# Exponentials over 1536 and 2048 columns, with the three score slots in one PSUM tensor

### What does this kernel compute?

```python
def attention(hidden, ctx, mask):            # hidden = layernorm(x)
    q = (hidden @ Wq.T + bq).reshape(B, N, 16, 16).transpose(0, 2, 1, 3)
    k = (ctx @ Wk.T + bk).reshape(B, T, 16, 16).transpose(0, 2, 1, 3)
    v = (ctx @ Wv.T + bv).reshape(B, T, 16, 16).transpose(0, 2, 1, 3)
    attn = softmax(einsum('bhnd,bhtd->bhnt', q, k) / 4 + mask, axis=-1)
    return einsum('bhnt,bhtd->bhnd', attn, v).transpose(0, 2, 1, 3).reshape(B, N, C) @ Wo.T + bo

def ffn(x):                                  # bw = mean|w| * sign(w), by row
    return gelu(x @ bw1.T + b1) @ bw2.T + b2

x = x + attention(layernorm(x), ctx, mask)
x = x + ffn(layernorm(x))
```

### What does the change do?

The three slots, formerly PSUM tensors of their own, become neighbours in one tensor of 6 x 512 columns. Slots are counted from the start of each visit (e mod 16 mod 3), so that the first score tile of every visit goes to slot 0. Of the 16 tiles of a visit, tiles 0 to 5 are read by four exponentials over 1536 columns (one and a half tiles each), tiles 6 and 7 by one over 2048, tiles 10 and 11 by one over 2048, and tiles 8, 9 and 12 to 15 by one over 1024 each. An exponential waits for every tile that it touches. The feed-forward layer and the q projection use other slots than before (0, 1 and 2 for what was in 2, 0 and 1).

```diff
-        slot = [es.enter_context(nc.psum_tensor(f"slot{i}", [P, 2 * S], F32)) for i in range(3)]
+        slots = es.enter_context(nc.psum_tensor("slots", [P, 6 * S], F32))
+        slot = [slots[:, i * 2 * S:(i + 1) * 2 * S] for i in range(3)]
...
         def up_bank(m):
-            return half_slot(2 if m % 4 < 2 else 0, m % 2)
+            return half_slot(0 if m % 4 < 2 else 1, m % 2)
...
-                if e >= 3:
+                to = slot[e % GS % 3]
+                if e % GS >= 3:
                     pe.wait_ge(exp_done, SLOTS * n + (e - 2))
-                elif e == 0 and not (isinstance(n, int) and n == 0):
-                    pe.wait_ge(exp_done, SLOTS * n)
+                elif e % GS == 0 and not (isinstance(n, int) and n == 0 and e == 0):
+                    pe.wait_ge(exp_done, SLOTS * n + e)
                 for a in range(2):
-                    last = nc.tensor.matmul(slot[e % 3][:, a * S:(a + 1) * S],
+                    last = nc.tensor.matmul(to[:, a * S:(a + 1) * S],
...
-            def down(p, m, to=(half_slot(1, 0), half_slot(1, 1))):
+            def down(p, m, to=(half_slot(2, 0), half_slot(2, 1))):
...
+            def exp_of(n, e, at, width, frees):
+                act.wait_ge(slot_ready, SLOTS * n + e + (at + width + 2 * S - 1) // (2 * S))
+                r = e % GS
+                if r in (10, 11):
+                    act.wait_ge(step_done, STEPS * n + (KC - 1) * (e // GS) + 2)
+                start, to = r % 3 * 2 * S + at, e % 8 * 2 * S + at
+                nc.scalar.activation(probs[:].rearrange("p e n -> p (e n)")[:, to:to + width], slots[:, start:start + width],
+                                     ACT.Exp, scale=SCALE).then_inc(exp_done, frees)
+
             def exps(n, first, end):
-                for e in range(first, end):
-                    act.wait_ge(slot_ready, SLOTS * n + e + 1)
-                    if e in (10, 11, 26, 27, 42, 43, 58, 59):
-                        act.wait_ge(step_done, STEPS * n + (KC - 1) * (e // GS) + (e % GS - 8) // 2 + 1)
-                    nc.scalar.activation(probs[:, e % 8, :], slot[e % 3][:], ACT.Exp, scale=SCALE).then_inc(exp_done, 1)
+                e = first
+                while e < end:
+                    r = e % GS
+                    if r in (0, 3):
+                        exp_of(n, e, 0, 3 * S, 1)
+                        exp_of(n, e, 3 * S, 3 * S, 2)
+                        e += 3
+                    elif r in (6, 10):
+                        exp_of(n, e, 0, 4 * S, 2)
+                        e += 2
+                    else:
+                        exp_of(n, e, 0, 2 * S, 1)
+                        e += 1
+                assert e == end
```

More of the change, by code:

```diff
@@ L491, in iteration @@
                     for c in range(CT):
-                        transpose_y(c, half_slot(2, c))
+                        transpose_y(c, half_slot(0, c))
                 if not last:
                     pe.wait_ge(exp_done, SLOTS * n + 43)
-                    project_q(1, half_slot(0, 0))
+                    project_q(1, half_slot(1, 0))
                     pe.wait_ge(q_lo, 2 * n + 3)
@@ L747, in iteration @@
                 if first:
-                    exps(n, 0, 4)
+                    exps(n, 0, 3)
                     act.wait_ge(w2_used, 1)
-                    exps(n, 4, 41)
+                    exps(n, 3, 41)
                 else:
@@ L758, in iteration @@
                     for c in range(CT):
-                        split_y(p, c, half_slot(2, c))
+                        split_y(p, c, half_slot(0, c))
                 if not last:
-                    q_high(n + 1, 1, half_slot(0, 0))
+                    q_high(n + 1, 1, half_slot(1, 0))
                     k_high(n + 1, 0, bank[1])
@@ L823, in _ @@
                     for c in range(CT):
-                        split_y(b, c, half_slot(2, c))
+                        split_y(b, c, half_slot(0, c))
                     for m in range(HC):
@@ L991, in split_h, with output @@
                                         ).then_inc(h_split, 1)
-            def output(b, src=(half_slot(1, 0), half_slot(1, 1)), through=xn2, res=y):
+            def output(b, src=(half_slot(2, 0), half_slot(2, 1)), through=xn2, res=y):
                 dve.wait_ge(f_ready, b + 1)
@@ L1095, in iteration @@
                     for c in range(CT):
-                        split_y(p, c, half_slot(2, c))
+                        split_y(p, c, half_slot(0, c))
                 if not last:
-                    q_low(n + 1, 1, half_slot(0, 0))
+                    q_low(n + 1, 1, half_slot(1, 0))
                     k_low(n + 1, 0, bank[1])
```

### What did one profiled run look like?

One profiled execution on the slowest core, in us unless ns is written; L12 is line 12 of the kernel. 1 busy time (PEld: TensorE's weight loads), 2 busy tenths in 40 slices (PEclk: granted clock), 3 DMA queues, 4 the chain that ended last, 5 costly groups with the idle time before them and its releaser, 6 DMA issues.

```text
span 801.8 us, 13486 instructions
## 1 busy us (share of the span) xinstructions
PE 743.9 (93%) x4578; PEld 375.2 (47%) x4578; DVE 471.9 (59%) x952; ACT 591.9 (74%) x663; POOL 16.5 (2%) x21
## 2 busy tenths in 40 slices
PE   6588899999999999999999999999999999988886
PEld 3433344364434734456443644347344564433575
DVE  4441376357844677256763578446772566727776
ACT  2288688967888678885889678886789858889421
POOL 0000000000000000000000000000000000000000
PEclk9799999999999999999999999999999999999988
DMA  7786389334880379514792349703794146930100
GB/s 238 140 196 158 70 172 188 98 54 123 176 175 26 52 175 186 136 26 108 148 182 85 52 124 185 162 26 52 177 189 105 26 127 127 178 93 1 53 27 29
DMA packets 42702, 93.15 MB, mean 116 GB/s; under 512 B 11056, under 2 KB 23856, under 8 KB 39472
## 3 DMA queue, kind: packets, MB, share of 16 engines
q1 hardware_dynamic: 42672, 92.78, 52.6%
HBM read 38.21 MB, written 4.19 MB: 53 GB/s over the span
## 4 chain that ended last, share of the span: by engine, by line
issue 95%; PE 3%; DVE 1%; POOL 0%; POOLq 0%; DVEq 0%
PE bank L384 1%; PE slot L373 1%; PE slot L384 0%; POOL rstd L282 0%; DVE h_parts L990 0%; DVE ctx_s L996 0%; DVE xn L996 0%; DVE ctx_s L1007 0%; POOLq L284 0%; DVE ctx_s L859 0%; PE bank L329 0%; DVE h_parts L988 0%; DVE xn L1007 0%; POOLq L282 0%; DVE flag L1187 0%
## 5 line engine op out<-in xcount | busy, mean ns | idle before, releaser
L733 ACT ACTIVATE probs<-slot 128x1024 f32<-128x1024 f32 x512 | 487.7, 1027 | 88.6 <-PE slot L349 68.4
L360 PE MATMUL bank<-probs,v_aug 128*32 128x512 f32 x2048 | 239.6, 597 | 0.0
L349 PE MATMUL slot<-q_stack,k_stack 64*128 64x512 f32 x1024 | 191.0, 454 | 27.0 <-ACT probs L733 18.5
L349 PEld LDWEIGHTS slot<-q_stack,k_stack 64*128 64x128 f32 x1024 | 83.9, 185 | 176.9 <-ACT probs L733 129.5
L360 PEld LDWEIGHTS bank<-probs,v_aug 128*32 128x32 f32 x2048 | 56.5, 109 | 123.2 <-issue 99.7
L743 ACT ACTIVATE hf<-slot,b_s,alpha 128x512 f32<-128x512 f32 x64 | 49.0, 777 | 57.4 <-DVE h_parts L990 47.2
L373 PE MATMUL slot<-x_parts,w_sign 128*128 128x512 f32 x256 | 74.0, 421 | 0.0
L314 PE MATMUL bank<-wv,ctx_s 128*128 128x256 f32 x256 | 67.1, 402 | 0.0
L307 PE MATMUL bank<-ctx_s,wk 128*128 128x512 f32 x112 | 53.5, 600 | 9.8 <-DVE k_split L885 9.8
L384 PEld LDWEIGHTS slot<-w_sign,h_parts 128*128 128x128 f32 x448 | 59.7, 191 | 5.9 <-DVE h_parts L990 2.4
L384 PE MATMUL slot<-w_sign,h_parts 128*128 128x256 f32 x448 | 62.3, 286 | 0.0
(11 more groups left out here) (116 smaller groups left out, 527.6 us busy)
## 6 DMA issues: line engine op xcount, KB each, us to landing
k_stack<-k_split SPq DMA_DIRECT2D x192, 128.0 KB, 4.5
q_stack<-q_split SPq DMA_DIRECT2D x256, 64.0 KB, 2.7
k_stack<-k_split SPq DMA_DIRECT2D x128, 64.0 KB, 2.3
stage<-in_mask SPq DMA_DIRECT2D x16, 512.0 KB, 4.1
xnT<-in_mask SPq DMA_DIRECT2D x16, 512.0 KB, 5.7
ctx_s<-in_ctx_t SPq DMA_DIRECT2D x7, 1024.0 KB, 4.9
xn<-in_x SPq DMA_DIRECT2D x9, 512.0 KB, 3.6
y<-in_x SPq DMA_DIRECT2D x7, 512.0 KB, 4.7
```

The source lines that it names most:

```text
L349: last = nc.tensor.matmul(slot[e % 3][:, a * S:(a + 1) * S], k_stack[ROWS * a:ROWS * (a + 1), p, kc * P:(kc + 1) * P], q_stack[ROWS * a:RO ...
L360: last = nc.tensor.matmul(bank[g % 2][32 * h:32 * h + 32, :], v_aug[:, kc, g % 2, (g // 2) * GH + h, :], probs[:, e % 8, (h % 2) * S:(h % ...
L733: nc.scalar.activation(probs[:, e % 8, :], slot[e % 3][:], ACT.Exp, scale=SCALE).then_inc(exp_done, 1)
```

### How fast was the old version?

| | busy, us | share of the span | instructions |
|---|---|---|---|
| TensorE matmul | 743.9 | 93% | 4578 |
| TensorE weight load | 375.2 | 47% | 4578 |
| ScalarE | 591.9 | 74% | 663 |
| VectorE | 471.9 | 59% | 952 |

### What happened to the run time?

The kernel now needs 6.0% more time.

The changed kernel took 851.63 us (median of 4 runs, 850.39 to 851.81) against 802.22 us before (median of 4). The ratio is 1.0603, with a 95% interval of 1.0559 to 1.0646: 6% slower, 49.4 us.

What follows compares the result with a forecast made beforehand. In the attention visits neither ScalarE nor TensorE alone was taken as the bound. Waits of 1.6 us less 0.5 to 0.8 saved gave about 0.9 us a visit, 29 us over 32, 23 counted: 826 us, range 806 to 843.

Steps and rivals of the forecast that it cites:

- the exponentials would stall on slots freed in lumps: Ahead of tiles 3 and 6 of each visit: ScalarE waits while two matmuls refill, about 0.7 us each, 1.4 us a visit.
- The later start of a visit: Ahead of a visit's first exponential, which waits for two score tiles: 0.2 us more a visit.
- The saving by an instruction removed: ScalarE's exponentials, 128 fewer in all: each removed one saves 0.12 to 0.20 us, 0.5 to 0.8 us a visit.
- 6 us would hide behind other work of TensorE: Of 29 us over 32 visits 23 count, as some waits fall where TensorE is held, chiefly around the feed-forward layer.
- The way it might have been faster: TensorE busy with projections or values hides both stalls; 128 removed instructions save up to 0.2 us each; chance 0.13.

### Why was the prediction right on the direction and wrong on the size?

The prediction was 826 us, 806 to 843; measured were 851.6 us. In what follows a visit is four heads with their 16 score tiles, there are four visits in each of the eight batches, and "the middle six batches" leaves out the first and the last.

- **That the exponentials would stall on slots freed in lumps: right, and it is the main cause.** The second 1536-column exponential frees two slots at its end, and the next one needs one of them filled, so ScalarE stands while TensorE fills it. That was forecast ahead of tiles 3 and 6 of a visit, at 0.7 us each. Measured were 0.60 and 0.65 us on the mean of the first visits of the middle six batches, where -0.04 (an overlap) and 0.06 us stood before: 1.23 us a visit. The 0.60 us are 0.06 us until the matmuls begin, 0.50 us for the pair and 0.04 us until the exponential begins; the forecast put the release alone at 0.08 us. With all exponentials at 1024 columns but these waits put in, the kernel took 852.1 us; with all at 1024 columns in the new layout and no such waits, 803.7 us. The waits make the whole loss, with the falls of the clock that came with them. Both halves of them are needed: with TensorE's late waits alone the kernel took 815.5 us, with ScalarE's waits for two tiles alone 821.2 us.
- **The later start of a visit, 0.2 us: right.** The gap ahead of a visit's first exponential grew from 1.44 to 1.67 us in the same visits.
- **The saving by an instruction removed, 0.12 to 0.20 us: the step that failed.** It was taken from the 0.203 us of an activation over one column, with and without 0.085 us of overlap taken off. ScalarE's busy time in exponentials fell by 6.4 us for 128 instructions, 0.05 us each, where 15 to 26 us were forecast. Successive exponentials overlap by 0.10 us and more, and a fixed part of 0.17 us in each is mostly covered by that. From the middle of the forecast that is 14 us too much; with 6.4 us in its place the forecast's own terms (1.6 us of waiting in each of 32 visits, 6 us of it hidden) give 802.8 + 51.2 - 6.4 - 6 = 841.6 us, inside its range. In the kernel's time the saving did not show at all: narrow exponentials with the same waits took 852.1 us and wide ones 851.6 us.
- **That 6 us would hide behind other work of TensorE, chiefly around the feed-forward layer: near right in size, wrong in place.** In the third visits, which hold that layer, both stalls stood in full (0.63 and 0.60 us more than before). In the fourth visits the one ahead of tile 3 hid behind a wait that was there already (1.24 us before, 1.30 us after). Over all 32 visits the gaps ahead of tile 3 grew by 15.9 us, those ahead of tile 6 by 22.4 us and those ahead of the first exponential by 8.5 us: 46.8 us, where 51 less 6 us had been forecast. (Some of the clock's delays stand in these gaps too.)
- **Left out: the clock of TensorE, about 10 us.** In five of the eight second visits the granted clock fell to half for 3.4 us, at a wait of TensorE or just behind one. Those visits took 19.4 to 20.0 us and the other three 18.4 us, which adds up to 6.0 us. Three more such stretches stand in the third and fourth visit of the last batch, which grew by 3.14 and 3.28 us where the middle six grew by 1.28 and 1.04 us: 4.1 us more. Before the change no visit had such a stretch, apart from the one at half clock with which both kernels begin.
- **The way it might have been faster, near 779 us,** asked that TensorE be busy elsewhere when the slots come free. It was not: its idle time ahead of score matmuls rose from 27.0 to 57.5 us. (Its own terms, 128 times 0.2 us, would give 777 us.)

Added up over the stretch from the first to the last exponential: 23 us were forecast, 14 us of savings were not there, the gaps took some 2 us more than forecast, and the clock took 10 us. That makes 49 us, and this stretch grew by 51.0 us. The corrections come from different views and are good to a few us each, so that the sum closes so well is partly luck; the wait ahead of tile 10, 0.06 to 0.20 us longer in the middle six batches, is not in it. Behind the last exponential the changed kernel took 3.5 us less, and that too goes with the clock: three stretches of 3.4 us at half clock stood there before and two after (besides one at the very end of each kernel). Over the kernels profiled, that part took 50.9 us with none of them, 52.0 us with one, 53.2 to 53.4 us with two and 56.3 to 56.8 us with three.

### What carries over to other kernels?

A wider instruction at the end of a ring saves only the fixed cost that overlap has not hidden; read it from the cadence of back-to-back ones (a four-in-a-row span), not from the duration of a tiny one. Against it stand the buffers that it takes and frees at once: with three slots and instructions over one and a half or two, the producer cannot work ahead, and each such handoff cost a release, a refill and the lost overlap, 0.6 us here against a saving of 0.05 us an instruction. To test such a change cheaply, keep the narrow instructions and give them the wide ones' waits: it gives the price of the waiting without the rest (here 49 us, the whole loss).

### What did the runs show of the hardware?

In the changed kernel TensorE's clock fell where it waited, but not at every such wait. Two second visits of the changed kernel, TensorE at the same place, first the one with the fall (a wait of 1.22 us ahead of six score matmuls, then three runs of `values`):

```profile
251.35 1.71 PE L351 MATMUL slots<-q_stack,k_stack 64*128 64x512 f32 x6 [1.22 <-ACT probs L736]
252.99 3.65 PE L362 MATMUL bank<-probs,v_aug 128*32 128x512 f32 x24
```

```profile
350.98 0.73 PE L351 MATMUL slots<-q_stack,k_stack 64*128 64x512 f32 x4 [1.22 <-ACT probs L736]
351.90 0.50 PE L351 MATMUL slots<-q_stack,k_stack 64*128 64x512 f32 x2 [0.18 <-ACT probs L736]
352.33 2.78 PE L362 MATMUL bank<-probs,v_aug 128*32 128x512 f32 x24
```

The windows view of the first (PE, PEld, DVE, ACT and POOL busy, granted clock, DMA share, GB/s):

```profile
252.00:254.80 2.80, 2.80 (x18) 0.79 (x18) 0.00 (x0) 1.20 (x2) 0.00 (x0) 0.50 0.17 67
254.80:257.00 2.20, 2.20 (x24) 0.52 (x16) 0.00 (x0) 1.88 (x1) 0.00 (x0) 1.00 0.00 0
```

After the same wait of 1.22 us one visit fell to a granted clock of 0.50 (1.2 GHz) and one did not; 24 matmuls took 3.65 us in place of 2.78 us. The Trainium skill (TensorE: Matmul & The Clock Gate, section "What's actually happening") tells of two states, 1.2 and 2.4 GHz, set by how busy the engine has been of late; the 0.50 and 1.00 of these rows are these two levels.

What decides between a fall and none is not shown. The kernel before has the same wait of 1.22 us in its fourth visits, and the clock stayed at 1.00 (a row of TensorE's timeline, and one of the windows view):

```profile
285.75 1.98 PE L307 MATMUL bank<-ctx_s,wk 128*128 128x512 f32 x4 [1.22 <-DVE k_split L885]
284.00:290.00 6.00, 4.78 (x32) 1.64 (x28) 3.49 (x5) 4.64 (x5) 0.00 (x0) 1.00 0.76 265
```

And the kernel with the new layout and all exponentials at 1024 columns, which took 803.7 us, has one fall in the second visit of the first batch, among shorter waits of 0.74, 0.32 and 0.42 us:

```profile
59.80:63.20 3.40, 3.23 (x14) 0.89 (x18) 0.43 (x1) 2.87 (x4) 0.00 (x0) 0.50 0.96 204
```

ScalarE's exponential out of PSUM costs the same 0.83 ns a column over 1024, 1536 and 2048 columns in one instruction (1024, 1448 and 1877 ns).
